# Embedding lookups moved from gathers to TensorE: eight fields in every tile, more in the first two

## The edit

The fields are reordered, so that those looked up come first: 12 tables of 1000 rows, then 9 of 1250. They are looked up in batches of 4 (1000 rows) or 3 (1250 rows). Tile 0 takes 6 batches (21 fields, 18 gathers), tile 1 takes 5 batches (18 fields, 21 gathers), every other tile takes 2 batches (8 fields, 31 gathers). The batches of tiles 2 to 15 are spread over the odd block two tiles ahead and the even block one tile ahead; those of tile 1 lie in block 0, one every 2 steps. The dense input, which had been split into three bf16 parts on 16 partitions and copied by 16 DMAs ahead of block 0, is loaded on 128 partitions and split with masks within block 2. The rows of tile 0 are written to DRAM in step 2 of block 0, and read back in step 10. The row copies of later tiles all stand in the odd block.

```diff
-LOOKED = (21, 23, 25, 27)
-GATHERS = [f for f in range(FIELDS) if f not in LOOKED]
-DISTANCE_AT, HOT_AT, LOOK_AT, CHOOSE_AT = 0, 3, 6, 8
-ROWS_AT = 10
-TURNS_AT = 3
+ROWS_1000 = (21, 23, 25, 27, 0, 6, 7, 8, 12, 17, 30, 37)
+ROWS_1250 = (1, 11, 14, 15, 18, 20, 26, 28, 29)
+LOOK_BATCHES = ((0, 4, LOW), (4, 4, LOW), (8, 4, LOW), (12, 3, LOW_1250), (15, 3, LOW_1250), (18, 3, LOW_1250))
+TILE_BATCHES = [6, 5] + [2] * (TILES - 2)
+LOOKED_FIELDS = [sum(count for _, count, _ in LOOK_BATCHES[:n]) for n in TILE_BATCHES]
+DENSE_BLOCK, DENSE_AT = 2, 2
+DISTANCE_AT, HOT_AT, LOOK_AT, CHOOSE_AT = (9, 15), (11, 17), (16, 19), (17, 20)
+FIRST_STEP = 2
+ROWS_AT = (0, 0, 1, 2)
+TURNS_AT = 2
+TOPS_AT = (1, 3)
+FIRST_WRITE_AT, FIRST_READ_AT = 2, 10

+def batch_at(block, step, places):
+    if block == 0:
+        i, off = divmod(step - (0, 0, 1, 2)[places], FIRST_STEP)
+        return (1, i) if off == 0 and 0 <= i < TILE_BATCHES[1] else None
+    at = step + (STEPS if block % TILE_BLOCKS == 0 else 0)
+    tile = block // TILE_BLOCKS + (1 if block % TILE_BLOCKS == 0 else 2)
+    table = (DISTANCE_AT, HOT_AT, LOOK_AT, CHOOSE_AT)[places]
+    return (tile, table.index(at)) if at in table and 2 <= tile < TILES else None

 # gpsimd
-                for f in GATHERS:
+                for f in range(LOOKED_FIELDS[tile], FIELDS):

 # sync, ahead of the blocks
-            for i, (part, weight_part) in enumerate(DENSE_PAIRS):
-                block_rows = dense_sb[i * DENSE:(i + 1) * DENSE, :]
-                sp.dma_start(block_rows[:, :BATCH], dense_parts[:, part, :BATCH]).then_inc(dense_ready, 16)
-                sp.dma_start(block_rows[:, BATCH:], dense_parts[:, weight_part, BATCH:]).then_inc(dense_ready, 16)

 # scalar
+            def round_dense(i, which):
+                at = dense_piece(i)
+                act.wait_ge(dense_loaded, 32)
+                if which:
+                    act.wait_ge(dense_rest, DENSE_SPLITS.index((i, which - 1)) + 1)
+                if which < 2:
+                    nc.scalar.copy(dense_part[:, at], dense_raw[:, at]).then_inc(dense_rounded, 1)
+                else:
+                    nc.scalar.copy(dense_sb[:, at], dense_raw[:, at]).then_inc(dense_ready, 1)

 # vector, in each step, behind multiply(block, step)
-                    if looking(block) and step == HOT_AT:
-                        make_high(looking(block))
-                    if looking(block) and step == CHOOSE_AT:
-                        choose(looking(block))
+                    if batch_at(block, step, 3):
+                        choose(*batch_at(block, step, 3), turn_bank[:, :])
+                    if batch_at(block, step, 1):
+                        make_high(*batch_at(block, step, 1))
+                    if block == DENSE_BLOCK and step >= DENSE_AT:
+                        for which in (1, 0):
+                            if 0 <= step - DENSE_AT - which < DENSE_PIECES:
+                                subtract_dense(step - DENSE_AT - which, which)

 # tensor, in each step, behind cin1, the moments and cin1_left
-                    if looking(block) and step == LOOK_AT:
-                        look(looking(block))
+                    if batch_at(block, step, 2):
+                        following_tile, i = batch_at(block, step, 2)
...
+                        if i or block == 0:
+                            pe.wait_ge(chosen_done, batches_before(following_tile) + i)
+                        look(following_tile, i, turn_bank[:, :])
```

More of the change, by code:

```diff
@@ L77 @@
 TILE_SUBS = TILE_CHUNKS * SUBS
-LOOKED = (21, 23, 25, 27)
-LOOKS, LOOK_STEP = len(LOOKED), 2
-LOW = 8
-HIGH = 1000 // LOW
-GATHERS = [f for f in range(FIELDS) if f not in LOOKED]
-GATHERED = len(GATHERS) * 16
-DISTANCE_AT, HOT_AT, LOOK_AT, CHOOSE_AT = 0, 3, 6, 8
+ROWS_1000 = (21, 23, 25, 27, 0, 6, 7, 8, 12, 17, 30, 37)
+ROWS_1250 = (1, 11, 14, 15, 18, 20, 26, 28, 29)
+ORDER = ROWS_1000 + ROWS_1250 + tuple(f for f in range(FIELDS) if f not in ROWS_1000 + ROWS_1250)
+SMALL = len(ROWS_1000) + len(ROWS_1250)
+LOOKS, LOOKED = 4, 8
+HIGH = 125
+LOW, LOW_1250 = 8, 10
+TENTH, TENTH_SHIFT = 6554, 16
+LOOK_BATCHES = ((0, 4, LOW), (4, 4, LOW), (8, 4, LOW), (12, 3, LOW_1250), (15, 3, LOW_1250), (18, 3, LOW_1250))
+TILE_BATCHES = [6, 5] + [2] * (TILES - 2)
+LOOKED_FIELDS = [sum(count for _, count, _ in LOOK_BATCHES[:n]) for n in TILE_BATCHES]
+GATHERED = [(FIELDS - n) * 16 for n in LOOKED_FIELDS]
+DENSE_PIECES = 5
+DENSE_BLOCK, DENSE_AT = 2, 2
+DENSE_SPLITS = [(at - which, which) for at in range(DENSE_PIECES + 1) for which in (1, 0) if 0 <= at - which < DENSE_PIECES]
+DISTANCE_AT, HOT_AT, LOOK_AT, CHOOSE_AT = (9, 15), (11, 17), (16, 19), (17, 20)
+FIRST_STEP = 2
 MOMENTS_AT = (3, 7)
@@ L95, with batches_before @@
 RESULT_AT = 10
-def turned_behind(tile):
-    return tile == 1
+def batches_before(tile):
+    return sum(TILE_BATCHES[:tile])
+def batch_at(block, step, places):
[6 more added lines that the diff above has]
+    return (tile, table.index(at)) if at in table and 2 <= tile < TILES else None
 def top_step(block, step):
     end = block == BLOCKS - 1
[L106 to L109, removed]
+    if block % 4 == 2 and block > 4 and step in TOPS_AT:
+        return block // 4 - 1, TOPS_AT.index(step)
+    if block % 4 == 0 and block >= 8 and step in TOPS_AT:
+        return block // 4 - 2, 2 + TOPS_AT.index(step)
     if end and step in (1, 5):
@@ L166, in tower @@
         pair_raw = scratch[:, :(GROUPS + 1) * 2 * OUT].rearrange("p (g x o) -> p g x o", g=GROUPS + 1, x=2)
[L167 to L171, removed]
+        table_scratch = moments[:HIGH, 0].rearrange("p m b -> p (m b)")
@@ new lines, in tower @@
+        more_at = (GROUPS + 1) * 2 * OUT
+        last_at = more_at + (len(ROWS_1000) - LOOKED) * LOW * DIM
+        more_raw = table_scratch[:, more_at:last_at]
+        last_raw = table_scratch[:, last_at:last_at + len(ROWS_1250) * LOW_1250 * DIM]
+        dense_cols = BATCH + HID1
+        dense_scratch = moments[:, 1].rearrange("p m b -> p (m b)")
+        dense_raw = dense_scratch[:, :dense_cols]
+        dense_part = dense_scratch[:, dense_cols:dense_cols + dense_cols // 2].bitcast(BF16)
@@ new lines, in tower @@
+        second_ids = dense_scratch[:, dense_cols + dense_cols // 2:].bitcast(I32)
+        first_scratch = slots[:, :, :, :].rearrange("p b u c -> p (b u c)").bitcast(I32)
+        ids_1000 = (len(ROWS_1000) - LOOKED) * TILE
+        first_wide = [wide_ids[:, i, :] for i in range(2)] + [first_scratch[:, i * LOOKS * TILE:(i + 1) * LOOKS * TILE] for i in range(4)]
+        second_wide = ([wide_ids[:, i, :] for i in range(2)]
+                       + [second_ids[:, :ids_1000]]
+                       + [second_ids[:, ids_1000 + i * 3 * TILE:ids_1000 + (i + 1) * 3 * TILE] for i in range(2)])
@@ L173, in tower @@
+        at = 4 * LOOKS * TILE
+        low_ids = first_scratch[:, at:at + TILES * LOOKED].rearrange("p (t f) -> p t f", t=TILES)
+        at += TILES * LOOKED
+        more_ids = first_scratch[:, at:at + 2 * (len(ROWS_1000) - LOOKED)].rearrange("p (t f) -> p t f", t=2)
+        at += 2 * (len(ROWS_1000) - LOOKED)
+        tens = [first_scratch[:, at + i * 2 * len(ROWS_1250):at + (i + 1) * 2 * len(ROWS_1250)].rearrange("p (t f) -> p t f", t=2)
+                for i in range(3)]
         cin1_ps = [ctx.enter_context(nc.psum_tensor(f"cin1_ps{i}", [P, SUBS * OUT], F32)) for i in range(2)]
-        cin2_ps = ctx.enter_context(nc.psum_tensor("cin2_ps", [OUT, TILE], F32))
+        cin2_bank = ctx.enter_context(nc.psum_tensor("cin2_bank", [OUT, 512], F32))
@@ L175, in tower @@
+        cin2_ps = cin2_bank[:, :TILE]
         mom_ps = ctx.enter_context(nc.psum_tensor("mom_ps", [P, STRIPS, 512], F32))
@@ L236, in turning, with wide_of, dense_piece @@
             return tile if block % TILE_BLOCKS == 1 and tile < TILES else None
-        def looking(block):
-            tile = tile_of(block) + 1
-            return tile if block % TILE_BLOCKS == 0 and tile < TILES else None
+        def wide_of(tile, i):
+            return (first_wide if tile == 0 else second_wide)[i] if tile < 2 else wide_ids[:, i, :]
+        def dense_piece(i):
+            return slice(i * 512, (i + 1) * 512)
         block = ctx.enter_context(nc.Block())
@@ L265, in rotate, with load_wide @@
                                      base_of(block, half)[at:at + count, :]).then_inc(left_loaded[b], 16)
-            sp.dma_start(ids_sb[:, :, :], ids).then_inc(ids_loaded, 16)
[L268 to L276, removed]
+            def load_wide(tile, i):
+                if i < 2:
+                    at_least(sp, distance_done, batches_before(tile - 1) + i + 1 if tile else 0)
+                field, count, _ = LOOK_BATCHES[i]
+                landed = wide_loaded[i] if i < 2 else (first_loaded, second_loaded)[tile][i - 2]
+                sp.dma_start(wide_of(tile, i)[:, :count * TILE],
+                             looked_ids[tile:tile + 1, field * TILE:(field + count) * TILE].to_broadcast([P, count * TILE])
```

(165 more changed lines are left out.)

93 lines of the change are left out of this document (37 added, 56 removed).

## What the kernel has to compute

```python
# ids: [2048, 39]; tbl_f: 1000, 1250, 12500 or 125000 rows of 16 floats
e = stack([tbl_f[ids[:, f]] for f in range(39)], axis=1)      # [2048, 39, 16]
# two CIN layers: all products of the fields, summed with weights
X1 = einsum('bdp,po->bod', outer(e, e), W0)                   # 39*39 pairs -> 128
X2 = einsum('bdp,po->bod', outer(e, X1), W1)                  # 39*128 pairs -> 128
z = sum(concat([X1, X2], axis=1), axis=-1)                    # [2048, 256]
h = concat([z, dense_ctx], axis=1)                            # + 16 dense columns
y = relu(relu(h @ W_top1 + b_top1) @ W_top2 + b_top2) @ W_top3
```

## The kernel as it stood

| what | value |
|---|---|
| time, median of 3 runs | 855.89 us (855.71 to 855.91) |
| profiled execution | 855.84 us, span 854.0 us |
| mean granted TensorE clock | 0.968 |
| TensorE busy | 737.1 us (86%) |
| TensorE weight loads busy | 698.2 us (82%) |
| GpSimd busy | 578.5 us (68%), 564 instructions |
| VectorE busy | 317.3 us (37%) |
| ScalarE busy | 285.2 us (33%) |
| share of the chain that ended last | GpSimd 67%, issue 20%, TensorE 11% |

### Profiler output for the unedited kernel

The page is one execution under the profiler, slowest core; times in us unless marked ns, Lnnn a source line. Parts: engine busy times, 40 slices in busy tenths (PEclk is TensorE's granted clock), DMA queues, the critical chain, the costliest instruction groups (busy, mean ns, idle before and its releaser), DMA issues.

```text
span 854.0 us, 18007 instructions
## 1 busy us (share of the span) xinstructions
PE 737.1 (86%) x7584; PEld 698.2 (82%) x7584; DVE 317.3 (37%) x471; ACT 285.2 (33%) x411; POOL 578.5 (68%) x564
## 2 busy tenths in 40 slices
PE   0015927989999898999989998999999998999988
PEld 0015926989999898989989998999898998999977
DVE  3103504344443435353524444253525253343310
ACT  2021131424252434343342523343432433252231
POOL 6777777777777777777777777777777777720000
PEclk9999957999999999999999998999999999999998
DMA  8238166465747464747546574556475563735100
GB/s 277 39 27 187 39 91 157 47 184 50 183 54 183 65 143 100 113 125 98 150 43 178 55 178 65 119 126 113 125 105 142 70 173 27 178 55 151 57 2 1
DMA packets 113954, 91.23 MB, mean 107 GB/s; under 512 B 82221, under 2 KB 91445, under 8 KB 113730
## 3 DMA queue, kind: packets, MB, share of 16 engines
q1 hardware_dynamic: 29906, 75.23, 31.0%
q10 hardware_dynamic: 66048, 10.23, 12.8%
q0 software_dynamic: 17920, 4.62, 9.1%
HBM read 19.23 MB, written 5.12 MB: 29 GB/s over the span
## 4 chain that ended last, share of the span: by engine, by line
POOL 67%; issue 20%; PE 11%; DMA 1%; ACT 1%; POOLq 0%; ACTq 0%
POOL emb L322 67%; PE cin_ps L617 4%; PE cin_ps L653 3%; PE mom_ps L641 1%; PE mom_ps L758 0%; PE turn_bank L667 0%; PE turn_bank L676 0%; DMA emb<-in_tbl,ids_sb 0%; PE cin_ps L628 0%; DMA ids_sb<-in_ids 0%; ACT moments L388 0%; PE turn_bank L683 0%; PE turn_bank L594 0%; PE cin_ps L750 0%; POOLq L118 0%
## 5 line engine op out<-in xcount | busy, mean ns | idle before, releaser
L322 POOL DMA_INDIRECT emb<-in_tbl,ids_sb x560 | 578.3, 1033 | 174.0 <-issue 170.4
L617 PE MATMUL cin_ps<-w_sb,pairs 128*128 128x128 f32 x3072 | 408.4, 283 | 53.6 <-DVE pairs L517 34.7
L617 PEld LDWEIGHTS cin_ps<-w_sb,pairs 128*128 128x128 f32 x3072 | 379.4, 197 | 65.9 <-issue 31.8
L517 DVE TENSOR_TENSOR pairs<-cols,slots 128x512 f32<-128x512 f32 x192 | 129.7, 692 | 252.8 <-DMA slots<-cols 160.8
L517 DVE TENSOR_TENSOR pairs<-slots 128x512 f32<-128x512 f32 x192 | 130.1, 691 | 137.6 <-PE cin_ps L617 134.8
L653 PE MATMUL cin_ps<-moments,w_sb 128*128 128x128 f32 x1248 | 178.8, 282 | 0.0
L653 PEld LDWEIGHTS cin_ps<-moments,w_sb 128*128 128x128 f32 x1248 | 159.5, 197 | 3.1
L388 ACT COPY moments<-mom_ps 128x1280 f32<-128x1280 f32 x64 | 78.4, 1226 | 205.2 <-PE mom_ps L641 205.2
L594 PE MATMUL turn_bank<-ident_sb,rows 128*128 128x128 f32 x244 | 38.7, 283 | 48.5 <-ACT rows L352 46.5
L641 PE MATMUL mom_ps<-diag,x_sb 32*128 32x80 f32 x2048 | 72.8, 278 | 1.5 <-ACT moments L388 1.5
L641 PEld LDWEIGHTS mom_ps<-diag,x_sb 32*128 32x128 f32 x2048 | 63.1, 186 | 9.2 <-issue 1.6
(11 more groups left out here) (54 smaller groups left out, 234.2 us busy)
## 6 DMA issues: line engine op xcount, KB each, us to landing
slots<-cols SPq DMA_DIRECT2D x224, 156.0 KB
slots<-cols SPq DMA_DIRECT2D x64, 200.0 KB
emb<-in_tbl,ids_sb POOLq DMA_INDIRECT x560
left_in<-cols SPq DMA_DIRECT2D x64, 112.0 KB
turned_rows<-rows ACTq DMA_DIRECT2D x16, 312.0 KB
x0t<-turned_rows ACTq DMA_DIRECT2D x16, 312.0 KB
left_in<-cols SPq DMA_DIRECT2D x64, 78.0 KB
wide_ids<-in_looked_ids SPq DMA_DIRECT2D x16, 256.0 KB
```

The costliest lines, as they stand in the source:

```text
L322: pool.indirect_dma_start(out=emb[:, s % 2, t, f * DIM:(f + 1) * DIM], out_offset=None, in_=tables[f], in_offset=bass.IndirectOffsetOnAxis ...
L517: nc.vector.tensor_tensor(pairs[:, n % PAIR_BUFS, :], slot[x], slot[y], ALU.mult).then_inc(pairs_done, 1)
L617: last = mm(cin1_ps[half][:, j * OUT:(j + 1) * OUT], pairs[:, n % PAIR_BUFS, j * P:(j + 1) * P], w0_sb[:, group, :], start=(group == 0 and ...
```

## Measured

Slower: a run takes 6.0% more time than it did.

The changed kernel takes 907.02 us (median; its runs lie between 902.73 and 913.19) for 855.8 us before: ratio 1.0605, 95% interval 1.0531 to 1.0679. It is 6% slower. The profiled execution took 902.73 us with a span of 900.8 us. Its mean granted clock is 0.954 there, for 0.968 before.

A forecast was written before the change was run, and what follows sets the result against it. It took GpSimd's gathers and TensorE to bound the kernel before, TensorE after. 855.9 - 38 (front) + 52 (steady tiles) + 5 (dense split) - 2 (last tile) = 873, taken as 864 us for possibly overcounted stalls; range 828 to 884.

The forecast's parts named there:

- GpSimd would leave the path and TensorE set the time: Steady tiles: with gathers cut from 560 to 473, GpSimd needs 41.4 us a tile, so TensorE becomes the bound.
- the choices would stall TensorE by 2.4 and 1.9 us a tile: Steady tile: each choose one step behind its look, next product queued behind it; stalls of 2.4 and 1.9 us.
- The forecast of 49.6 us for a steady tile: Steady tiles on TensorE: each was to take near 49.6 us, for 45.9 now.
- its own terms (44.0, 0.9, 4.3 and 0.6 to 1.0): Steady tile: 44.0 us without waits, 0.9 second lookup's matmuls, 4.3 choose stalls, about 0.6 to 1.0 more.
- the forecast was +52 us: Steady tiles: +3.7 us a tile x 14 tiles = +52 us.
- the tile of before was put at 45.9 us: Steady tile of the kernel before: (829 - 140)/15 = 45.9 us.
- about 1 us would be lost because the row copies stand just ahead of the transposes: Odd block of a steady tile: all four row copies just ahead of the transposes, about 1 us more.
- the gain at the front: Tile 1's block was to start near 102 us instead of near 140, no longer waited for: 38 us gained.
- the dense split (put at 5 us): Block 2: splitting the dense input inside it adds some 5 us.
- The earlier start: Head of the kernel: fewer tile 0 gathers and no dense copies move the first products from 68.7 to about 48 us.
- The sum had come to 873 us: Whole kernel: 855.9 - 38 + 52 + 5 - 2 = 873 us, the -2 for a last tile without lookups.
- the step down: Whole kernel: 873 us lowered to 864 because the stalls may be counted too high.

## Afterwards

### Why the prediction was wrong in size, and right in direction

The main cause of the measured outcome: each steady tile makes TensorE wait twice for VectorE, because the choice stands one step behind its lookup and the next product is queued behind the choice; the first of these waits also lets TensorE's clock fall in some tiles. With both choices moved two steps later and the second lookup's mask one step later, and all the work kept, the kernel took 829.6 us instead of 907.0, and 0.972 of the kernel before instead of 1.0605.

- That GpSimd would leave the path and TensorE set the time was right. The gathers went from 560 to 473 and from 67% of the chain to nothing, and TensorE's share became 69%. TensorE was already busy for 193 to 194 us of every 200 in the steady part before, so there was little to win behind the gathers: with the waits gone the tile took 45.75 us, against 46.44 before.
- That the choices would stall TensorE by 2.4 and 1.9 us a tile was right in its mechanism and somewhat too high. Product to product the gaps were 2.0 us (484.42 less 481.50 less the 0.9 us of a step) and 1.7 us (492.14 less 489.55 less 0.9); the profile counts 1.86 and 1.53 us of them as idle. The prediction let the choice start 0.3 us behind the lookup; in the rows of the kernel before it starts 0.03 us behind it (511.43 less 510.34 less 1.06), and with that the same terms give stalls of 1.95 and 1.5 us. The price rests on VectorE's fixed order. The Trainium skill, page "PSUM — Partial Sum Buffer", section "Engine vs sequencer instructions", says that VectorE's queue is strictly first in, first out; the trace agrees, with 3.49 us in which VectorE sat before the choice with products still to make.
- The forecast of 49.6 us for a steady tile was close to the 49.7 us that a tile took without a fall of the clock, though its own terms (44.0, 0.9, 4.3 and 0.6 to 1.0) add up to 49.8 to 50.2. What was missing is the clock: 52.6 us in the four tiles where it fell, about 12 us in all, a term that the sum did not have. With the first choice alone moved (and the second lookup's mask one step later), the kernel took 858.9 us and the clock stayed at 1.00 from 190 to 790 us. For the steady part as a whole the forecast was +52 us and the measurement +51.9, by luck: the falls of the clock were left out, but the tile of before was put at 45.9 us and took 46.4 (7 us in 14 tiles), and the first and the last of the 14 intervals took only 46.7 and 46.0 us.
- That about 1 us would be lost because the row copies stand just ahead of the transposes does not show as a wait: the list of waits has 3.0 us of transposes behind column copies in the whole run, 2.2 of them in one wait at 90.49 us. A rest of that size is there all the same: with both choices moved the tile took 45.75 us, 0.85 more than the 44.0 of TensorE undisturbed and the 0.9 of the lookup. No run shows what it is.
- The step that failed is the gain at the front, a term that was sized too high. It was put at 38 us: tile 1's first block, said to start near 140 us, was to start near 102. But 140 was read from a table of busy time by stretch, where TensorE is thin until 140 us; in the timeline of the kernel before, the first product of that block is made at 125.31 us. After the change it is made at 105.12. So the gain there was 20 us, and little of it lasted. From this first product to the copy of the block's second half it is 27.3 us before and 42.0 us after. Two things that VectorE has to do ahead of its next products lie in this block, and their costs overlap: with the subtractions and first roundings of the dense split (put at 5 us) left out, the block, from copy to copy, took 29.75 us instead of 40.33; with the split kept and the choices moved away from their lookups it took 31.55. When tile 0's result was stored, 5.1 us of the gain were left, for the 33 that the sum had (38 less 5). That is 28 us; without them the measured 907 would be about 879 us (an estimate), inside the stated range of 828 to 884.
- The earlier start itself was used up before that. The first product came 21.5 us sooner (47.16 for 68.67 us), but block 0 then ran five chained lookups, and the sums of tile 0's second block were copied out at 106.83 us for 106.72 before. With two lookups in block 0 instead of five, tile 0's result came 10 us sooner and the kernel took 892.2 us. The 20 us at tile 1 go with another place in the program: the first transpose of its rows is made at 86.73 us, within tile 0's second block, for 108.71 us before, behind that block. Which part of them needed the fewer gathers was not run.
- The sum had come to 873 us, and was taken down to 864 because the stalls might be counted too high. They were, by 0.6 us a tile or some 8 us, but the falls of the clock, about 12 us, had been left out, so the step down went the wrong way. With 5.1 in place of 33 the same sum gives 855.9 - 5.1 + 52 - 2 = 901, beside 902.73 for the profiled run and 907.02 for the median; the 52 in it is right by luck, as said above.

### What to carry to other kernels

When an engine that works in fixed order has to read another's result, count what the producer still has to do between the two places in the program; if that is less than the consumer's reading and its next delivery together, every round pays the difference. Here 2.9 us passed between the start of the step behind the lookup and the first matmul of the next product (481.50 to 484.42), with that one step (0.9 us) to fill them; three steps hid them, and the move was worth 77 us with not an instruction less. And read the start of a block from its first instruction in the timeline, not from where a table of busy time gets dense: that mistake was worth 15 us here.

### What the runs showed of the hardware

TensorE's granted clock fell behind an idle stretch of 1.86 us (at 431.59 us of the changed kernel's profile: 0.68 and 0.64 in the next two stretches of 5 us), with matmuls taking 2.01 us in place of 1.13, and cost 2.9 us in that tile. It did so in some of the tiles and not in others with the same wait (at 484.42 us the clock stayed up), and with the waits of 1.53 us alone it stayed at 1.00 from 190 to 790 us. Whether the waits of 1.86 us would bring it down without the second one 8 us behind each was not tried. In the kernel before, a step of eight matmuls took 2.05 us behind an idle stretch of 3.02 us (at 523.24 us) and 1.13 us behind one of 3.17 us (at 336.17 us), so here too the length of the wait alone does not tell. The Trainium skill, page "TensorE: Matmul & The Clock Gate", section "What's actually happening", has the clock at either of two levels, 1.2 or 2.4 GHz. The rows agree: between 120 and 125 us of the changed kernel the granted clock was 0.50, and a step of eight matmuls took 2.08 us (at 120.64 us) for 1.06 us at a clock of 1.00 (at 481.50 us). 0.68 and 0.64 are means of stretches at both levels. The run times of the changed kernel went with the mean clock: 902.73 and 903.58 us at 0.954 and 0.960, 913.19 and 910.46 us at 0.944 and 0.945.
